# The receptance mix and its first sums moved from the last stage into the experts' stage

## What was changed

Three things are done. In the prologue, parts of the program order of TensorE, ScalarE and VectorE are exchanged. In the experts' stage, each expert now also mixes one batch row: the row of x2 is loaded with its preceding token in front, ScalarE weighs it, VectorE adds, and the mixed row goes to a new scratch tensor in DRAM. At the end of the last expert the receptance sums of rows 0 and 1 are made and their gates opened. The finishing stage loads the mixed rows from DRAM in a ring of three, has no mixing of its own, and keeps the rows of x2 at a pitch of 512 in place of 513.

```diff
             convolve1(1)
-            convolve1(2)
             project(0, 1)
             inputs(0, 1)
+            convolve1(2)
+            pe.wait_ge(s["steps"], 7)
+            for q in range(2):
+                outputs(0, q)
+            for q in range(2):
+                inputs(1, q)
             convolve1(3)
-            pe.wait_ge(s["steps"], 7)
-            for q in range(2):
-                outputs(0, q)
-            for q in range(2):
-                inputs(1, q)
             for q in range(2):
                 project(1, q)
...
+            def keep_conv1(k):
                 act.wait_ge(s["conv1_summed"], k // 2 * 2 + 2)
                 a(conv[:, k, :], conv_ps[k], ACT.Identity, bias=conv_b[:, k:k + 1]).then_inc(s["conv1_ready"], 1)
+
+            for k in range(2):
+                keep_conv1(k)
+            for q in range(2):
+                split_high(0, 0, q)
+            for k in range(2, KD):
+                keep_conv1(k)
             act.dma_start(wh, ins["Wh"]).then_inc(s["wh_landed"], 16)
-            for q in range(2):
-                split_high(0, 0, q)
             soft_first(1)
             soft_last(1)
...
+            convolve(2, 1, 0, CONVS // 2)
             for q in range(2):
                 split_low(1, 1, q)
-            convolve(2, 1, 0, CONVS // 2)
...
+        self.wr = carve(KD, D)
+        self.xr = [carve(KD, T) for _ in range(self.XR_RING)]
+        self.stream = [carve(KD, T) for _ in range(self.RING)]
+        self.gate = [carve(KD, T) for _ in range(2)]
+        self.top = carve.top
+        self.r_ps = banks[0:2]
...
+    def load(self, sp, x2_d, i):
+
+        if i >= self.RING:
+            sp.wait_ge(self.s["final_ready"], i - self.RING + 1)
+        sp.dma_start(self.stream[i % self.RING], x2_d[:, :, i, :]).then_inc(self.landed[i % self.RING], 16)
+
+    def load_mixed(self, sp, xr_d, i):
+
+        if i >= self.XR_RING:
+            sp.wait_ge(self.s["r_summed"], KD * (i - self.XR_RING + 1))
+        sp.dma_start(self.xr[i % self.XR_RING], xr_d[:, :, i, :]).then_inc(self.xr_landed[i % self.XR_RING], 16)
+
+    def receptance(self, pe, i):
+
+        pe.wait_ge(self.xr_landed[i % self.XR_RING], 16 * (i // self.XR_RING + 1))
+        for m in range(KD):
+            if i >= 1 or m >= 2:
+                pe.wait_ge(self.s["gate_ready"], KD * i + m - 1)
+            for k in range(KD):
+                last = self.nc.tensor.matmul(self.r_ps[m % 2][:, 0:T], self.wr[:, k, m * P:(m + 1) * P],
+                                             self.xr[i % self.XR_RING][:, k, :], start=k == 0, stop=k == KD - 1)
+            last.then_inc(self.s["r_summed"], 1)
+
+    def open_gate(self, act, i, first, last):
+
+        for m in range(first, last):
+            act.wait_ge(self.s["r_summed"], KD * i + m + 1)
+            if i >= 2:
+                act.wait_ge(self.s["gated_ready"], KD * (i - 2) + m + 1)
+            self.nc.scalar.activation(self.gate[i % 2][:, m, :], self.r_ps[m % 2][:, 0:T], ACT.Tanh,
+                                      scale=0.5).then_inc(self.s["gate_ready"], 1)
...
+            def load_x2(e):
+                sp.dma_start(x2_row[:, :, 1:], x2_d[:, :, bass.ds(e, 1), :].rearrange("p k b t -> p k (b t)"))\
+                    .then_inc(s["x2_landed"], 16)
+                sp.dma_start(x2_row[:, :, 0:1], halo[:, :, bass.ds(e, 1)]).then_inc(s["x2_landed"], 16)
+
+            def store_mixed(e):
+                sp.dma_start(xr_d[:, :, bass.ds(e, 1), :].rearrange("p k b t -> p k (b t)"), xr_row)\
+                    .then_inc(s["xr_stored"], 16)
 
...
+                if later(e, 1):
+                    sp.wait_ge(s["xr_made"], KD * e)
+                    store_mixed(e - 1)
+                else:
+                    sp.dma_start(maa_r, ins["maa_r"]).then_inc(s["maa_landed"], 16)
+                    sp.wait_ge(s["halo_made"], 1)
+                load_x2(e)
 
             experts(sp, one)
+            sp.wait_ge(s["turned"], KD * E)
+            sp.wait_ge(s["wk_ready"], KD * E)
+            sp.wait_ge(s["xr_stored"], 16 * (E - 1))
+            sp.dma_start(gating.wr, ins["wr"]).then_inc(gating.s["wr_landed"], 16)
+            for i in range(gating.XR_RING):
+                gating.load_mixed(sp, xr_d, i)
+            sp.wait_ge(s["h_summed"], KF * E)
+            for i in range(2):
+                gating.load(sp, x2_d, i)
+            sp.wait_ge(s["xr_made"], KD * E)
+            store_mixed(E - 1)
+            sp.wait_ge(s["xr_stored"], 16 * E)
 
...
+            pe.wait_ge(s["xT_ready"], KD * E)
+            pe.wait_ge(gating.s["wr_landed"], 16)
+            for i in range(2):
+                gating.receptance(pe, i)
...
+            def weigh_last(e, k):
+                if k == 0:
+                    if not later(e, 1):
+                        act.wait_ge(s["share_ready"], 2)
+                    act.wait_ge(s["x2_landed"], 32 * (e + 1))
+                    if later(e, 1):
+                        act.wait_ge(s["xr_stored"], 16 * e)
+                nc.scalar.activation(xr_row[:, k, :], x2_row[:, k, 0:T], ACT.Copy, scale=maa_last[:, k:k + 1])\
+                    .then_inc(s["weighed"], 1)
 
...
             experts(act, one)
+            for i in range(2):
+                gating.open_gate(act, i, 0, KD)
 
         @block.vector
...
+            def mix_in(e, k):
+                dve.wait_ge(s["weighed"], KD * e + k + 1)
+                v.scalar_tensor_tensor(out=xr_row[:, k, :], in0=x2_row[:, k, 1:], scalar=maa_now[:, k:k + 1],
+                                       in1=xr_row[:, k, :], op0=ALU.mult, op1=ALU.add).then_inc(s["xr_made"], 1)
+
...
                 if not is_last(e):
                     split_wk(e + 1)
+                for k in range(KD):
+                    mix_in(e, k)
 
...
-            def load(i):
-                if i >= RING:
-                    sp.wait_ge(s["final_ready"], i - RING + 1)
-                sp.dma_start(stream[i % RING][:, :, 1:], x2_d[:, :, i, :]).then_inc(landed[i % RING], 16)
-
-            sp.dma_start(maa_r, ins["maa_r"]).then_inc(s["maa_landed"], 16)
-            load(0)
-            sp.dma_start(wr, ins["wr"]).then_inc(s["weights_landed"], 16)
-            for i in range(1, RING):
-                if i >= 3:
-                    sp.wait_ge(s["weighed"], KD * (i - 2))
-                load(i)
+            for i in range(2, RING):
+                gating.load(sp, x2_d, i)
+                if i + 1 < RING:
+                    gating.load_mixed(sp, xr_d, i + 1)
             for i in range(B):
-                sp.wait_ge(s["final_ready"], i + 1)
+                sp.wait_ge(final_ready, i + 1)
                 sp.dma_start(out.rearrange("p (k b t) -> p k b t", k=KD, b=B)[:, :, i, :], final).then_inc(stored, 16)
                 if i + RING < B:
-                    load(i + RING)
+                    gating.load(sp, x2_d, i + RING)
+                    gating.load_mixed(sp, xr_d, i + RING)
...
-                    pool.wait_ge(s["final_ready"], i + 1)
...
-            def receptance(i):
-                pe.wait_ge(s["xr_ready"], KD * (i + 1))
-                for m in range(KD):
-                    if i >= 1 or m >= 2:
-                        pe.wait_ge(s["gate_ready"], KD * i + m - 1)
-                    for k in range(KD):
-                        last = nc.tensor.matmul(r_ps[m % 2][:, 0:T], wr[:, k, m * P:(m + 1) * P], xr[i % 2][:, k, :],
-                                                start=k == 0, stop=k == KD - 1)
-                    last.then_inc(s["r_summed"], 1)
-
...
                     for c in range(NC):
                         last = nc.tensor.transpose(t_ps[k][:, c * P:(c + 1) * P],
                                                    rows[i % 2][c][:, k * P:(k + 1) * P], ident)
                     last.then_inc(s["turned"], 1)
 
-            pe.wait_ge(s["weights_landed"], 16)
-            receptance(0)
             turn(0)
-            receptance(1)
             turn(1)
-            receptance(2)
+            gating.receptance(pe, 2)
             for i in range(B):
                 if i + 2 < B:
...
-            def weigh_last(i):
-                act.wait_ge(landed[i % RING], 16 * (i // RING + 1))
-                act.wait_ge(s["halo_ready"], i + 1)
-                for k in range(KD):
-                    if i >= 1:
-                        act.wait_ge(s["xr_ready"], KD * (i - 1) + k + 1)
-                    a(weighed[:, k, :], stream[i % RING][:, k, 0:T], ACT.Copy, scale=maa_last[:, k:k + 1])\
-                        .then_inc(s["weighed"], 1)
...
                       accum_out=column(sides, i, k)).then_inc(s["sides_ready"], 1)
 
-            act.wait_ge(s["share_ready"], 1)
-            weigh_last(0)
-            weigh_last(1)
-            open_gate(0, 0, KD)
-            weigh_last(2)
             absolute(0)
             exponent(0)
-            open_gate(1, 0, KD)
-            weigh_last(3)
             for i in range(B):
                 if i + 2 < B:
```

(107 more changed lines are left out.)

15 lines of the change are left out of this document (3 added, 12 removed).

## What the kernel has to compute

```python
def _L2_cond_ref(x, token_ids, shift_state, time_maa_k, time_maa_r, w_recept, w_key, w_value):
    xprev = jnp.concatenate([shift_state[:, None, :], x[:, :-1]], axis=1)
    dxprev = xprev - x
    xk = x + dxprev * time_maa_k
    xr = x + dxprev * time_maa_r
    ...
    h = jnp.square(jax.nn.relu(jnp.einsum('ecd,edf->ecf', expert_in, w_key)))
    expert_out = jnp.einsum('ecf,efd->ecd', h, w_value)
    ...
    y = out_pad[slot].reshape(B, T, D)
    r = jax.nn.sigmoid(jnp.einsum('btd,ed->bte', xr, w_recept))
    return r * y

def _L3_cond_ref(x, random_values):
    ax = jnp.abs(x)
    p = ax / jnp.sum(ax, axis=1, keepdims=True)
    pi = jnp.exp(p * 2.0)
    thresholds = pi / jnp.sum(pi, axis=1, keepdims=True)
    cum = jnp.cumsum(thresholds, axis=1) + 0.001
    chosen_idx = jnp.sum(cum <= random_values[:, None, :], axis=1, keepdims=True)
    gathered = jnp.take_along_axis(ax, chosen_idx, axis=1)
    return x * (ax >= gathered)
```

## Baseline

| what | value |
|---|---|
| median of 3 runs | 4111.47 |
| lowest, highest | 4107.68, 4112.68 |
| the profiled execution, its time / its span | 4110.3 / 4108.6 |
| TensorE busy, whole span | 3880.3 (94%) |
| VectorE busy, whole span | 3022.5 (74%) |
| ScalarE busy, whole span | 1696.7 (41%) |
| experts' stage, 3200 to 3300: PE, DVE, ACT busy | 97.44, 46.95, 41.47 |
| finishing stage, 3900 to 4000: PE, DVE, ACT busy | 90.84, 98.76, 74.91 |
| mean granted TensorE clock | 0.985 of full speed |

### One profiled run, no edit

The page is one execution under the profiler, slowest core; times in us unless marked ns, Lnnn a source line. Parts: engine busy times, 40 slices in busy tenths (PEclk is TensorE's granted clock), DMA queues, the critical chain, the costliest instruction groups (busy, mean ns, idle before and its releaser), DMA issues. The chain is left out here.

```text
span 4108.6 us, 111991 instructions
## 1 busy us (share of the span) xinstructions
PE 3880.3 (94%) x44162; PEld 2552.2 (62%) x44162; DVE 3022.5 (74%) x9889; ACT 1696.7 (41%) x5364; POOL 290.3 (7%) x362
## 2 busy tenths in 40 slices
PE   7999999999999999999999999999769999997995
PEld 6566666666656666665666666666457888775442
DVE  7888888888878888887888888875545544552798
ACT  5334333333433333343333333433234444443675
POOL 1000000000000000000000000000000000001343
PEclk9999999999999999999999999999989999998998
DMA  6311111112111111211111112100043343333353
GB/s 241 83 29 27 27 35 27 33 37 30 27 28 35 27 32 30 37 27 28 27 35 27 32 36 31 27 17 15 12 166 123 137 157 135 123 113 123 123 185 113
DMA packets 387868, 266.99 MB, mean 65 GB/s; under 512 B 288953, under 2 KB 322233, under 8 KB 384292
## 3 DMA queue, kind: packets, MB, share of 16 engines
q1 hardware_dynamic: 365648, 184.21, 18.1%
q0 software_dynamic: 17696, 66.79, 4.2%
q10 hardware_dynamic: 4020, 9.10, 0.6%
HBM read 176.48 MB, written 83.92 MB: 63 GB/s over the span
## 5 line engine op out<-in xcount | busy, mean ns | idle before, releaser
L415 PE MATMUL bank<-buf,buf 128*16 128x256 f32 x32768 | 1872.3, 380 | 64.3 <-DVE buf L754 55.0
L415 PEld LDWEIGHTS bank<-buf,buf 128*16 128x16 f32 x32768 | 905.9, 97 | 885.6 <-DVE buf L754 81.8
L888 PE MATMUL bank<-buf,buf 128*128 128x256 f32 (+1 forms) x3072 | 1036.0, 337 | 5.6 <-DVE buf L1059 2.7
L889 PE MATMUL bank<-buf,buf 128*128 128x256 f32 (+1 forms) x3072 | 977.7, 318 | 0.0
L890 PE MATMUL bank<-buf,buf 128*128 128x256 f32 (+1 forms) x3072 | 977.1, 318 | 0.0
L648 DVE SCALAR_TENSOR_TENSOR buf<-buf,buf,buf 128x256 f32<-128x256 f32 x1860 | 846.7, 481 | 0.8 <-issue 0.8
L732 DVE STREAM_TRANSPOSE buf<-bank 128x256 f32<-128x256 f32 x1024 | 459.6, 449 | 447.4 <-PE bank L415 407.8
L604 ACT ACTIVATE buf<-buf 128x96 f32<-128x96 f32 x1024 | 290.6, 284 | 1137.8 <-DVE buf L737 1137.5
L888 PEld LDWEIGHTS bank<-buf,buf 128*128 128x128 f32 x3072 | 580.7, 189 | 255.7 <-issue 216.2
L890 PEld LDWEIGHTS bank<-buf,buf 128*128 128x128 f32 x3072 | 582.8, 190 | 41.1
L889 PEld LDWEIGHTS bank<-buf,buf 128*128 128x128 f32 x3072 | 583.6, 190 | 38.6
(11 more groups left out here) (143 smaller groups left out, 2969.2 us busy)
## 6 DMA issues: line engine op xcount, KB each, us to landing
buf<-in_wk SPq DMA_DIRECT2D x16, 2048.0 KB, 9.9
buf<-in_wv SPq DMA_DIRECT2D x16, 2048.0 KB, 9.3
buf<-in_xT SPq DMA_DIRECT2D x62, 496.0 KB, 3.9
buf<-in_xB SPq DMA_DIRECT2D x32, 512.0 KB, 3.8
expert_in_scratch<-buf POOLq DMA_DIRECT2D x16, 1024.0 KB, 22.2
x_scratch<-buf SPq DMA_DIRECT2D x32, 512.0 KB, 9.6
buf<-expert_in_scratch SPq DMA_DIRECT2D x16, 1024.0 KB, 11.9
expert_out_scratch<-buf POOLq DMA_DIRECT2D x64, 256.0 KB, 4.8
```

What stands on the lines that cost most here:

```text
L415: last = mm(gate_ps[hf][32 * j:32 * j + B, 0:HCOLS], hist[:, k, at_step(slot_at)], wh[:, k, j * GCOLS + hf * HCOLS:j * GCOLS + (hf + 1) * ...
L888: nc.tensor.matmul(out, left[0], right[0], start=first, stop=False)
L889: nc.tensor.matmul(out, left[0], right[1], start=False, stop=False)
```

## Timing with the edit

The kernel now needs 0.82% less time.

The changed kernel takes 4076.66 us (median of 4 runs, 4076.0 to 4079.18) beside 4111.86 us for the kernel before in the same job: a ratio of 0.9918, with a 95% interval of 0.99 to 0.9935. The profiled executions have spans of 4074.2 and 4108.6 us, 34.4 us apart.

| stretch | before | after | difference |
|---|---|---|---|
| start to the last scatter of the recurrent stage | 2992.31 | 2987.65 | -4.66 |
| to the last output copy of the last expert | 773.13 | 783.00 | +9.87 |
| to the second row's scan | 82.94 | 64.01 | -18.93 |
| second row's scan to the sixteenth's | 238.14 | 217.08 | -21.06 |
| to the end | 22.08 | 22.46 | +0.38 |

The account below looks back on a forecast made before the run. The prediction took TensorE to bound the experts' stage, and VectorE the steady rows, where TensorE would become the limit. Prologue, finishing start and rows gave 4111.5 - 10 - 16 - 17 = 4068 us, range 4052 to 4086.

Parts of the forecast that it names:

- The mix should be hidden: Experts' stage: TensorE is busy 97%, ScalarE and VectorE half free, so mixing one row per expert adds no time.
- The rival that was named: Experts' stage: mix in in-order queues starts each expert 3.5 us late, 56 us in all, 4124 us; chance of slower 0.03.
- 10 us from the prologue: Prologue: the next window's convolution (11.96 us) fills VectorE's 12.37 us idle time before the split; 10 us off.
- 16 us at the start of the finishing stage: Finishing stage's start: second combine follows first scan directly; row 1's scan at about 3832 instead of 3848.38, 16 us off.
- 17 us from the rows: Steady rows: without the mix TensorE becomes the limit, 16.1 us per row instead of 17.28; 17 us off over 14 rows.

## Looking back

### Why the prediction was right in its direction and range, and where it missed

The prediction was 4068 us, from three gains of 10, 16 and 17 us, in a range of 4052 to 4086; the kernel took 4076.66, beside 4111.86 before. The direction and the range held. The main cause is the one named: the mix of a row with its preceding token, 2.73 us of VectorE per batch row, left the finishing stage, which VectorE filled, for the experts' stage, where VectorE waits half the time. The steady rows of the finishing stage went from 17.3 to 15.49 us apart, 21.1 us in all; and as rows no longer have to be loaded, weighed and mixed before their first sums, the way from the last expert to the second row's scan fell by another 18.9 us. The prologue gave 4.7. Against them stands 9.9 us in the experts' stage, the step that failed. The forecast had 43 us and the spans show 34.4: it was too high by 5.3 us in the prologue and 9.9 in the experts' stage, too low by 2.9 and 4.1 in the two terms of the finishing stage, and 0.4 were lost at the end. That the sum is only 8.6 us off is luck in part.

- **"The mix should be hidden" in the experts' stage, at no cost.** The added work is hidden, as forecast, but the stage became 9.9 us longer. The new tiles were allocated ahead of the hidden values, TensorE's stationary operand in the output sums, and moved them to another offset in the on-chip memory, and TensorE's 64 output sums took 5.58 us each in place of 5.44. With the new tiles allocated last and everything else kept, the sums took 5.44 again, the whole stage what it took before (773.1 us), and the kernel 4068.07 us. The kernel before, with only 384 unused bytes put in front of the hidden values, had sums of 5.58 and took 4120.32 us in one run, beside 4109.23 without them. The rival that was named, late starts of each expert through the in-order queues of ScalarE and VectorE, did not occur: ahead of the hidden sums TensorE waits for VectorE 2.7 us in the whole stage, once, in both kernels.
- **10 us from the prologue.** The convolution did fill the wait, and the first transpose of the recurrence came 9.2 us earlier. Half was given back one step later: VectorE waited 4.79 us for the next window's load, which before had been hidden behind the late convolution. With that load issued 12 us earlier, 3.32 us of the wait remained, since the transfer engines were full of zero stores. The term was mis-sized, 4.7 for 10, because only VectorE's and TensorE's order were read and not the load that the earlier start would need.
- **16 us at the start of the finishing stage.** Measured 18.9. The reason given, that the second combine would follow the first scan at once, is what the trace shows. But moving the sums of two rows into the last expert contributed nothing to it: with them put back behind the barrier the kernel took 4076.73 us. The gain comes from the rows being mixed beforehand. With both rows' sums ahead of the barrier, the gathers start late and TensorE idles 12.3 us for them; with both behind it, the first combine came 16 us earlier, but the second waited 8.31 us for its own sums and gates. With one row's sums on each side TensorE idled about 3 us, the second scan came 12.2 us earlier, and the kernel took 4063.54.
- **17 us from the rows, TensorE becoming the limit at 16.1 us per row.** Measured 21.1, at 15.49 per row. TensorE's own work per row was read too high, at 15.7, and there were no hand-over waits: 13.74 us for the sums and 1.75 for the transposes fill the row exactly. The forecast also counted 14 rows, where only 12 of the 14 distances were 17.3 us before; the last two were 15.42 already. So the gain was 1.8 us for each of 12, and not 1.2 for each of 14. Nor is TensorE the limit alone: with a quarter of the receptance sums left out it was busy 84% and rows stayed 15.50 us apart, since VectorE's chain takes as long. VectorE's busy time without the mix, about 14.5, was a wrong floor; the chain has a wait of 0.71 us for the last sum of absolute values besides. The trace of before already had the answer, in those last two rows, which no longer mix anything.

What stays open: 9.0 of the 9.9 us of the experts' stage are the output sums; the other 0.9 went too when the new tiles were put last, but where they lie was not found. The 0.4 us at the end were not traced, and the two better arrangements were not run together.

### What to carry to other kernels

When a stage is bound by one engine, moving work off that engine into a stage where it idles pays in full, down to the length of the next chain; the last iterations of the loop, where the moved work has already run out, show that length before anything is changed. Work moved ahead of a barrier fills what the limiting engine would have idled there, and beyond that holds back everything that can only start behind the barrier (here the gathers), so it should be cut to that size. Put new tiles behind the ones that a saturated TensorE reads, or compare the time of one product before and after: a new allocation can cost as much as added work. An earlier start also needs its transfers earlier, and where the transfer engines are full, issuing them earlier buys little.

### What the hardware did that was not expected

- Sums of 24 products with 128 by 128 stationary and 128 by 512 moving values took 5.44 or 5.58 us, by where the stationary tiles lay (389 or 395 ns for the record of one product, 188 ns for the weight load in both); 384 bytes made the difference, with no other work. Only the shifts of 384 and 16768 bytes were tried. The Trainium skill, "SBUF — State Buffer", section "Operand start alignment", gives the rule for where an operand may start and adds that it "is about legality, not speed"; here both places were legal, and the speeds differed by 2.6%.
- GpSimd's last product of a row, 128 by 2048 values, took 4.17 us before and 4.53 after the change (medians of 16). Its input went from a pitch of 513 to one of 512 values and its tiles moved; which of the two did it was not tried. It is off the path but for the last row.
- Two limits can be equal: the chain of waits names TensorE for the finishing stage, and leaving out 3.4 us of TensorE's work per row changed nothing in the time of a row.
